# First layer's expert outputs scattered into four zeroed DRAM regions instead of onto the residual rows, and attention's first statistics moved ahead of its constants

**Profile.** The page is one execution under the profiler, slowest core; times in us unless marked ns, Lnnn a source line. Parts: engine busy times, 40 slices in busy tenths (PEclk is TensorE's granted clock), DMA queues, the critical chain, the costliest instruction groups (busy, mean ns, idle before and its releaser), DMA issues. The chain is left out here.

```text
span 1015.4 us, 28445 instructions
## 1 busy us (share of the span) xinstructions
PE 799.9 (79%) x10491; PEld 603.5 (59%) x10492; DVE 536.1 (53%) x2145; ACT 532.1 (52%) x1002; POOL 447.0 (44%) x442
## 2 busy tenths in 40 slices
PE   3999999982115987777703999999999999299996
PEld 3787788861002655545501567677677665199995
DVE  1477777773885453332105336656656653455553
ACT  1455555551001332222202899999999999156663
POOL 2112222222005688888753044484483554434443
PEclk9999999996555999898856899999999999699998
DMA  2181111112203344443323554364364361133331
GB/s 57 57 224 47 48 48 48 32 35 68 8 0 80 61 65 66 67 66 67 40 40 107 160 114 110 93 142 110 87 147 110 87 147 34 42 91 91 91 89 33
DMA packets 73174, 78.93 MB, mean 78 GB/s; under 512 B 19611, under 2 KB 61467, under 8 KB 73059
## 3 DMA queue, kind: packets, MB, share of 16 engines
q1 hardware_dynamic: 53251, 58.03, 22.9%
q0 software_dynamic: 19136, 17.96, 9.8%
q10 hardware_dynamic: 672, 1.34, 0.5%
HBM read 46.89 MB, written 30.83 MB: 77 GB/s over the span
## 5 line engine op out<-in xcount | busy, mean ns | idle before, releaser
L1454 ACT ACTIVATE d_weights<-d_ps 125x750 f32<-125x750 f32 x384 | 284.7, 794 | 34.7 <-PE d_ps L1289 24.2
L1289 PE MATMUL d_ps<-d_qs,d_ks 96*32 96x375 bf16 (+1 forms) x3072 | 196.8, 328 | 13.8 <-DMA d_qs<-split_q 12.6
L1381 PE MATMUL d_ps<-d_weights,d_v_wide 125*32 125x188 f32 (+2 forms) x2944 | 192.3, 330 | 1.4 <-issue 1.4
L1381 PEld LDWEIGHTS d_ps<-d_weights,d_v_wide 125*32 125x32 f32 x2944 | 95.1, 111 | 33.0 <-issue 2.5
L997 POOL DMA_INDIRECT residual_rows<-c_ys,c_ids_out x64 | 101.8, 1590 | 25.1 <-issue 20.4
L1289 PEld LDWEIGHTS d_ps<-d_qs,d_ks 96*32 96x32 bf16 (+1 forms) x3072 | 76.7, 96 | 59.1 <-issue 20.3
L1523 POOL DMA_INDIRECT moe_rows<-d_rows,d_place x48 | 59.0, 1229 | 113.0 <-DVE d_place L1688 83.2
L558 POOL TENSOR_TENSOR rs<-ve,minus_half 125x6 f32<-125x6 f32 x24 | 31.9, 1329 | 168.5 <-DVE ve L604 168.5
L986 POOL DMA_INDIRECT c_xs<-x_rows,c_ids x64 | 64.0, 999 | 80.6 <-DVE c_ids L1094 64.8
L1072 ACT ACTIVATE c_hT<-c_ps,c_b 128x512 f32<-128x512 f32 x64 | 44.0, 687 | 97.7 <-PE c_ps L1035 97.3
L1936 POOL DMA_INDIRECT out<-e_out,e_token x54 | 52.4, 971 | 74.5 <-DVE e_out L2039 74.2
(11 more groups left out here) (276 smaller groups left out, 1548.7 us busy)
## 6 DMA issues: line engine op xcount, KB each, us to landing
e_rows<-moe_rows SPq DMA_DIRECT2D x54, 128.5 KB, 2.1
split_k<-d_parts SPq DMA_DIRECT2D x8, 562.5 KB
d_ks<-split_k SPq DMA_DIRECT2D x16, 281.2 KB
d_qs<-split_q SPq DMA_DIRECT2D x15, 281.2 KB
c_w<-L_ffn_W SPq DMA_DIRECT2D x16, 256.0 KB, 3.2
split_q<-d_parts SPq DMA_DIRECT2D x7, 562.5 KB, 3.8
xpad<-x SPq DMA_DIRECT2D x16, 187.5 KB, 3.1
x_rows<-x SPq DMA_DIRECT2D x8, 375.0 KB
```

What stands on the lines that cost most here:

```text
L1289: mm = pe.matmul(out[c:end], lhsT[:, c:end], rhs, tile_position=(0, c), **flags)
L1381: mm = pe.matmul(ps_ao[half][32 * j:32 * j + 32, columns], v_wide[:, i, GROUP_HEADS * g + j, :], weights[:, s % WEIGHT_RING, j, columns], ...
L1454: act.activation(weights[:, s % WEIGHT_RING, 2 * u:2 * u + 2, :], ps_scores[u], ACT.Sigmoid, scale=HEAD_D ** -0.5)\
```

**Old kernel.**

| | before |
|---|---|
| median of 3 runs | 1018.94 us (1016.84 to 1020.22) |
| profiled execution, its time | 1017.31 us |
| profiled execution, its span | 1015.4 us |
| busy in the span: PE, DVE, ACT, POOL | 799.9, 536.1, 532.1, 447.0 us |
| mean granted TensorE clock | 0.899 of full speed |
| DMA traffic | 78.93 MB, HBM read 46.89, written 30.83 |

**Task.**

```python
h = tok(x)                                  # convolution, 64 -> 128 channels
h = h + attention_0(layernorm(h), ...)      # causal softmax attention
h = h + ffn_0(layernorm(h), ...)
h = h + attention_1(layernorm(h), ...)      # 8 heads, sigmoid weights
h = h + ffn_1(layernorm(h), ...)            # top-1 router

# ffn_0: the experts choose tokens
vals, idx = top_k(softmax(x_flat @ Wr, axis=0).T, 1024)      # for each of 8 experts
out_e = gelu(x_flat[idx] @ W1 + b1) @ W2 + b2
output = zeros_like(x_flat).at[idx].add(vals[..., None] * out_e)
```

**Change tried.** Four DRAM regions, each as large as the residual rows, take the scatters of the first layer's experts: experts 0 and 2 write region 0, 1 and 3 region 1, 4 and 6 region 2, 5 and 7 region 3. The first expert of a pair writes without adding, the second adds. All regions are filled with zeros by plain DMAs from a zeroed tile: regions 0 and 1 beside the stores of the first attention, regions 2 and 3 from the selection's SP queue. The residual rows are loaded during the expert stage; regions 0 and 1 and two batches of region 2 are loaded back and added by DVE in that stage (18 adds of 125 x 768), the other 14 pieces by DVE ahead of each batch's statistics in the second attention. The weights of experts 2 to 7 are issued by ACT instead of SP. An adding scatter waits for the first expert of its pair instead of the expert just before. In the second attention DVE takes the first statistics and the first batch's projections before the constants. The diff, cut to its core:

```diff
+REGION_OF = (0, 1, 0, 1, 2, 3, 2, 3)
+REGIONS = max(REGION_OF) + 1
+LATE_RING = 4
+EARLY_BATCHES = 2
...
+    T.addend = [ctx.enter_context(nc.sbuf_tensor(f"addend_{n}", [TILE, TILES, D], F32)) for n in range(LATE_RING)]
+    T.addend_loaded = [ctx.enter_context(nc.semaphore(f"addend_loaded_{n}")) for n in range(LATE_RING)]
+    T.nothing = ctx.enter_context(nc.sbuf_tensor("nothing_in_rows", [TILE, TILES * D], F32))
+    T.regions_filled = ctx.enter_context(nc.semaphore("late_regions_filled"))
+    T.late_added = ctx.enter_context(nc.semaphore("late_added"))
...
-def load_residual(sp, T, rows, n, semaphore):
-    sp.dma_start(T.resid[:, n * TILES:(n + 1) * TILES, :],
-                 rows[n * SEQ:(n + 1) * SEQ, :].rearrange("(p i) d -> p i d", i=TILES)).then_inc(semaphore, 16)
+def in_batch(rows, n):
+
+    return rows[n * SEQ:(n + 1) * SEQ, :].rearrange("(p i) d -> p i d", i=TILES)
+
+
+def completed(region):
+
+    return max(e for e in range(EXPERTS) if REGION_OF[e] == region)
+
+
+def early_pieces():
+
+    return [(r, n) for r in range(REGIONS - 2) for n in range(BATCH)] + [(REGIONS - 2, n) for n in range(EARLY_BATCHES)]
+
+
+def late_pieces():
+
+    return [(r, n) for n in range(BATCH) for r in range(REGIONS - 2, REGIONS) if (r, n) not in early_pieces()]
+
+
+def late_regions_filled():
+    return 16 * (REGIONS - REGIONS // 2) * BATCH
+
+
+def load_late_piece(sp, T, regions, piece):
+    r, n = late_pieces()[piece]
+    if piece >= LATE_RING:
+        sp.wait_ge(T.late_added, piece - LATE_RING + 1)
+    sp.dma_start(T.addend[piece % LATE_RING][:], in_batch(regions[r], n)).then_inc(T.addend_loaded[piece % LATE_RING], 16)
...
+            def fill_regions(b):
+
+                row = SEQ * b
+                for region in regions[:REGIONS // 2]:
+                    sp.dma_start(region[bass.ds(row, SEQ), :].rearrange("(p i) d -> p (i d)", i=TILES), nothing[:])\
+                        .then_inc(regions_filled, 16)
...
+                    fill_regions(b + 1)
...
+            sp.wait_ge(nothing_made, 1)
...
+            pool.memset(nothing[:], 0.0).then_inc(nothing_made, 1)
...
+            for region in regions[REGIONS // 2:]:
+                for b in range(BATCH):
+                    sp.dma_start(region[SEQ * b:SEQ * b + SEQ, :].rearrange("(p i) d -> p (i d)", i=TILES), T.nothing[:])\
+                        .then_inc(T.regions_filled, 16)
...
+        def load_weights(eng, e):
+            parity = e % 2
+            wait(eng, y_read, PER_EXPERT * (e - 1))
+            eng.dma_start(b1_sb[parity][:], b1[e]).then_inc(w_loaded[parity], 16)
+            eng.dma_start(w1_sb[parity][:], w1[e]).then_inc(w_loaded[parity], 16)
+            eng.dma_start(w2_sb[parity][:], w2[e].rearrange("(f p) d -> p f d", p=128)).then_inc(w_loaded[parity], 16)
+            eng.dma_start(b2_sb[parity][:], b2[e].partition_broadcast(128)).then_inc(w_loaded[parity], 16)
+
         @block.sync
         def _(sp):
-            for e in range(EXPERTS):
-                parity = e % 2
-                wait(sp, y_read, PER_EXPERT * (e - 1))
-                sp.dma_start(b1_sb[parity][:], b1[e]).then_inc(w_loaded[parity], 16)
-                sp.dma_start(w1_sb[parity][:], w1[e]).then_inc(w_loaded[parity], 16)
-                sp.dma_start(w2_sb[parity][:], w2[e].rearrange("(f p) d -> p f d", p=128)).then_inc(w_loaded[parity], 16)
-                sp.dma_start(b2_sb[parity][:], b2[e].partition_broadcast(128)).then_inc(w_loaded[parity], 16)
-            for r in range(RING):
-                sp.wait_ge(scattered[r], 64 * (GROUPS // RING))
-            load_residual(sp, T, h2_rows, 0, T.h3_loaded[0])
+            def wait_landed(e):
+                for G in range(PER_EXPERT * e, PER_EXPERT * (e + 1)):
+                    sp.wait_ge(scattered[G % RING], 64 * (G // RING + 1))
+
+            load_weights(sp, 0)
+            load_weights(sp, 1)
+            sp.wait_ge(y_read, 1)
+            for n in range(BATCH):
+                sp.dma_start(T.resid[:, n * TILES:(n + 1) * TILES, :], in_batch(h2_rows, n)).then_inc(resid_loaded, 16)
+            for piece, (r, n) in enumerate(PIECES):
+                if n == 0:
+                    wait_landed(completed(r))
+                wait(sp, added, piece - ADDENDS + 1)
+                sp.dma_start(addend[piece % ADDENDS][:], in_batch(regions[r], n)).then_inc(addend_loaded[piece % ADDENDS], 16)
+            wait_landed(EXPERTS - 1)
+            load_late_piece(sp, T, regions, 0)
...
             def scatter(G):
 
-                if G and G % PER_EXPERT == 0:
-                    for last in range(G - PER_EXPERT, G):
-                        pool.wait_ge(scattered[last % RING], 64 * (last // RING + 1))
+                e = G // PER_EXPERT
+                adds = REGION_OF[e] in REGION_OF[:e]
+                if adds and G % PER_EXPERT == 0:
+                    before = max(n for n in range(e) if REGION_OF[n] == REGION_OF[e])
+                    for first in range(PER_EXPERT * before, PER_EXPERT * (before + 1)):
+                        pool.wait_ge(scattered[first % RING], 64 * (first // RING + 1))
+                if REGION_OF[e] >= REGIONS // 2 and not adds:
+                    pool.wait_ge(T.regions_filled, late_regions_filled())
                 pool.wait_ge(y_scaled, G + 1)
                 for i in range(GROUP):
                     pool.indirect_dma_start(
-                        out=h2_rows[:, :], out_offset=bass.IndirectOffsetOnAxis(ap=ids_out[:, G % RING, i:i + 1], axis=0),
-                        in_=ys[:, G % RING, i, :], in_offset=None, compute_op=ALU.add).then_inc(scattered[G % RING], 16)
+                        out=regions[REGION_OF[e]][:, :],
+                        out_offset=bass.IndirectOffsetOnAxis(ap=ids_out[:, G % RING, i:i + 1], axis=0),
+                        in_=ys[:, G % RING, i, :], in_offset=None,
+                        compute_op=ALU.add if adds else ALU.bypass).then_inc(scattered[G % RING], 16)
...
+                if G % PER_EXPERT == 1 and 2 <= G // PER_EXPERT + 1 < EXPERTS:
+                    load_weights(act, G // PER_EXPERT + 1)
...
+            def add(piece):
+
+                r, n = PIECES[piece]
+                batch = T.resid[:, n * TILES:(n + 1) * TILES, :]
+                if piece == 0:
+                    dve.wait_ge(resid_loaded, 16 * BATCH)
+                wait(dve, added, piece - BATCH + 1)
+                dve.wait_ge(addend_loaded[piece % ADDENDS], 16 * (piece // ADDENDS + 1))
+                dve.tensor_tensor(batch, batch, addend[piece % ADDENDS][:], ALU.add).then_inc(added, 1)
+
+            piece = 0
             for G in range(GROUPS + LOOK_AHEAD):
                 if G < GROUPS:
                     if G % PER_EXPERT == 0:
@@ -1113,9 +1205,16 @@
                     find(G)
                 if G >= LOOK_AHEAD:
                     scale(G - LOOK_AHEAD)
-
-
-def sigmoid_attention(nc, ctx, T, ps, h3_rows, split_q, split_k, moe_rows):
+                for _ in range(ADDS_PER_GROUP):
+                    if piece < len(PIECES) and G >= PER_EXPERT * (completed(PIECES[piece][0]) + 1) + LOOK_AHEAD + 2:
+                        add(piece)
+                        piece += 1
+            for piece in range(piece, len(PIECES)):
+                add(piece)
+            dve.wait_ge(added, len(PIECES))
...
-        load_residual(sp, T, h3_rows, 1, h3_loaded[1])
+        load_late_piece(sp, T, regions, 1)
         store_split(sp, 0, 1)
         load_stack(sp, 0, 1, 0)
         sp.wait_ge(stack_loaded[0], 96)
         for which in range(2):
             load_stack(sp, 0, which, 1)
-        for n in range(2, BATCH):
-            load_residual(sp, T, h3_rows, n, h3_loaded[2])
+        loaded = 2
+
+        def load_late(b):
+
+            nonlocal loaded
+            while loaded < len(LATE) and LATE[loaded][1] <= b:
+                load_late_piece(sp, T, regions, loaded)
+                loaded += 1
+
+        load_late(3)
         for b in range(1, BATCH):
             for which in range(2):
                 store_split(sp, b, which)
             for g in range(2):
                 for which in range(2):
                     load_stack(sp, b, which, g)
+            load_late(b + 3)
...
-            if b == 2:
-                pool.wait_ge(h3_loaded[2], 16 * (BATCH - 2))
...
+            batch = T.resid[:, TILES * b:TILES * (b + 1), :]
+            for piece, (_, n) in enumerate(LATE):
+                if n == b:
+                    dve.wait_ge(T.addend_loaded[piece % LATE_RING], 16 * (piece // LATE_RING + 1))
+                    dve.tensor_tensor(batch, batch, T.addend[piece % LATE_RING][:], ALU.add).then_inc(T.late_added, 1)
+                    dve.drain()
...
+        dve.wait_ge(T.weights_loaded, 16 * T.LOADS)
+        prepare_stats(0)
+        first_norm()
+        for n in range(2):
+            take_turned(0, n)
+        take_first_projected(1, 0)
+        take_first_projected(1, 1)
+        take_first_projected(0, 0)
+        first_low(1)
```

(66 more changed lines are left out.)

**After the run.** Run time went down by 1.6%.

The changed kernel takes 1002.58 us, the median of 4 runs (996.89 to 1004.12), against 1017.89 us (1015.43 to 1020.22, 4 runs) for the kernel before: a fall of 15.3 us. The ratio, estimated over all runs of both, is 0.9837 with a 95% interval of 0.9816 to 0.9858. The profiled execution after took 1004.12 us with a span of 1002.2 us, so it is the longest of the four, and the two profiles, 13.2 us apart in span, show about 2 us less than the medians do.

A forecast was written before the change was run, and what follows sets the result against it. POOL sets the pace in the first layer's experts, at 12.8 us a group. Plain writes, the dropped wait and earlier statistics give about -23 us, against 4 us of side effects: -19 us, so 1000 us, range 992 to 1011.

The forecast's parts named there:

- a dropped wait: First layer's experts: the 2.45 us wait before the last expert's scatters goes.
- the earlier statistics: Second attention: first statistics, at 533.18 behind constants waiting for POOL, start some 2 us earlier, less one added DVE operation.
- The price of a plain write: First layer's experts: plain scatters take 971 ns, not 1590; each saves about 0.62 us, 32 of them 20 us.
- The forecast group of four plain scatters and four gathers: First layer's experts: a group of plain writes takes about 10.3 us, against 12.8 us with adding scatters.
- PE as the next limit: First layer's experts: PE can keep about 9.8 us a group, so it limits the plain groups at times.
- The reserve of 4 us for side effects: Expert stage: 18 DVE adds, their loads and residual loads beside the gathers, and PE limiting at times, cost 4 us.
- The zeroing lies beside stages that hardly use the DMA engines: Zeroing of the regions: placed beside stages with little DMA use; no cost of its own was given.

**Why the prediction was right, and where its terms were off.**

The forecast was 1000 us, and 1002.58 us were measured against 1017.89 us before. Its sum was about 23 us gained and 4 us lost. The gains came out as forecast: 19.3 us for the plain writes, measured without the rest, 2.15 us for a dropped wait and 1.4 us for the earlier statistics. The losses did not: they are what is missing from these 22.9 us, 7.5 us by the medians and 9.7 us by the two profiles.

**Main cause.** In the first layer's experts GpSimd issues gathers and scatters one after the other, almost without a gap, so each issue that gets shorter shortens the stage. Turning 32 of 64 adding scatters into plain writes is the gain. With all scatters adding again and the rest of the change kept, the kernel took 1019.46 us, 16.9 us more than with them, and the stretch of the scatters went from 168.6 back to 186.0 us. With the plain writes of four experts alone, aimed at a tensor that nothing reads and so left out of the sum, the kernel before took 996.49 us, 21.2 us less than the 1017.73 us measured beside it, and that run showed 982 ns for a plain issue of 128 rows beside 1585 ns for an adding one.

**The price of a plain write: right.** The forecast took it from another indirect write of the same row size in the last stage, at 971 ns, and expected 20 us from the 32 plain writes. The scatters together fell by 17.8 us in the profile, from 101.8 to 84.0 us. Summed from the timeline, the plain ones came to 1.01 us and the adding ones to 1.62 us, a little longer than before. With VectorE's adds cut to one column they were 1.00 and 1.59 us, so the adds explain the excess of the adding ones and little of that of the plain ones. The forecast group of four plain scatters and four gathers, 10.3 us, was 10.4 us.

**PE as the next limit: not contradicted.** It was expected at about 9.8 us a group, just below GpSimd. It was busy 36.0 of the 41.5 us of the first four plain groups, and GpSimd kept the pace; no run let PE set it, so the 9.8 us were not measured as a limit.

**The reserve of 4 us for side effects: too small, and partly for the wrong reason.** The forecast named the 18 adds by VectorE and the traffic of their loads together. The run that cut each add to one column, with the same loads, shortened the stretch by 5.6 us, all of it in GpSimd's issues: a gather that starts while a full add of 125 x 768 runs takes 1.42 us, and the same gather beside the small one 0.94 us. The loads as such showed no price. The Trainium skill, SBUF — State Buffer, section "Who interferes with whom", says that a VectorE instruction with two inputs in SBUF contends with GpSimd instructions that read SBUF, and that a probe saw no stall of DMAs beside such an operation. The first half fits these rows, for the issues that start while an add runs; the second does not carry over to them, as these issues of indirect DMAs got 0.5 us longer.

**"The zeroing lies beside stages that hardly use the DMA engines": wrong at its end.** The 16 transfers queued in the selection, at about 130 GB/s, were still moving when the first gathers came. PE's first transposition came 11.4 us after the first gather instead of 8.6 us, a cost of 2.8 us that the forecast did not have. With that zeroing moved into the first attention the interval was 8.6 us again. That move cost more than it gave: 9.0 us in the first attention, where a load of the input was delayed and PE waited 7.5 us for it, and 1007.0 us in all.

**The wait between experts and the earlier statistics: right in size.** They were forecast at 2.45 us and some 2 us less one added operation. The 2.45 us ahead of the last expert's scatters became 0.30 us, and from the end of the scatters to the first rsqrt of the second attention it is 10.45 us instead of 11.85, with one more add in it. The other 13 adds in the second attention fit under it: from that rsqrt to the end it is 479.9 us, and was 480.1. No run moved the statistics alone; in the run of plain writes alone, with the old order, the interval from the last scatter to the rsqrt was 11.15 us, so half of the 1.4 us may not be the new order's.

**What stays open.** The first gather started 2.95 us later in the profile after. It was 1.5 and 2.6 us later in two other profiles with the same zeroing (all scatters adding, and the adds cut to one column), and 0.8 us in that of plain writes without any zeroing. Of the 2.95 us, 1.2 us stand already at the end of PE's first 60 products, before and after:

```profile
9.24 8.32 PE L334 MATMUL ps<-w_conv,xpad 128*125 128x128 f32 x60 [9.24 <-DMA b_conv<-conv_b]
```

```profile
9.35 9.44 PE L380 MATMUL ps<-w_conv,xpad 128*125 128x128 f32 x60 [9.35 <-DMA b_conv<-conv_b]
```

They end at 18.8 us, and the first zeroing transfer was issued at 20.0 us, so zeroing does not explain this part. Another 1.2 us came between GpSimd's rsqrts at 80.5 and 99.1 us (78.6 and 96.1 us before), where PE waited 1.0 us for a load of the input that it had not waited for before. It is the kind of load for which PE waited 7.5 us when all zeroing lay in that stage, but with the same zeroing and all scatters adding it did not wait at all. How much of the 2.95 us the zeroing brings was not settled.

**What to carry to other kernels.**

Where one engine issues everything in a row, count its issues and the length of each kind: here the adding form of an indirect write cost 0.6 us more than the plain one, and pairs of targets turned half of them into plain ones. What makes that possible (zeroing, reading back, adding) has to be placed where its engine and its queue have room: VectorE adds beside the issuing engine took back 5.6 us, and zeroing transfers that were not done in time 2.8 us. Here only issues that started while an add ran got longer, so where in time an operation falls matters, and not only how long it is. A run that puts back one operand (plain or adding), and one that makes that change alone, bound the gain and the price of all the rest.

**What the runs showed of the hardware.**

- An indirect scatter of 128 rows of 512 B occupies GpSimd for 982 ns as a plain write and 1585 ns as an adding one, in the same run.
- An indirect DMA issue of GpSimd that starts while an f32 add of VectorE with both inputs in SBUF runs gets longer by a little less than what is left of the add: 0.94 to 1.42 us for a gather with some 0.55 us left, 1.55 to 1.72 us for an adding scatter with 0.29 us left. An add that starts 1.19 us into an issue leaves it at 1.55 us. Cut to one column a partition, the add does not stretch the gathers (0.94 us). A comparison with one tensor input (128x1024, f32 to f16) stretched a gather too, to 1.37 us.
- Zeroing writes from a tile of 125 partitions with 3 KB each ran at about 130 GB/s during the selection, where nothing else moved, with the 16 DMA engines busy about three tenths of the time, so 16 of them (6.1 MB) need some 47 us, by estimate. The engines were far from full, and other shapes of the transfer were not tried. The DMA view of the changed kernel, 230 to 345 us in 40 slices, shows it (busy tenths, then GB/s):

```profile
DMA  2330243110055554333333333333336588321111
GB/s 56 89 108 23 62 93 109 29 49 9 1 20 14 14 14 30 121 109 130 129 126 130 129 131 130 129 130 130 130 142 245 180 217 246 84 48 24 48 24 49
```
